# One block for key, query and attention stages: the barrier between them removed, three heads' queries moved to the end, the rotation tables built earlier

**Profile.** One profiled execution on the slowest core, in us unless ns is written; L12 is line 12 of the kernel. 1 busy time (PEld: TensorE's weight loads), 2 busy tenths in 40 slices (PEclk: granted clock), 3 DMA queues, 4 the chain that ended last, 5 costly groups with the idle time before them and its releaser, 6 DMA issues. The chain is left out here.

```text
span 5153.0 us, 68479 instructions; the slowest of 8 cores (5142.9 to 5153.0 us)
## 1 busy us (share of the span) xinstructions
PE 4859.2 (94%) x23314; PEld 2240.0 (43%) x23314; DVE 2862.9 (56%) x3514; ACT 1658.4 (32%) x2009; POOL 376.9 (7%) x398
## 2 busy tenths in 40 slices
PE   6999799999399999995999999999999987999999
PEld 3444344444144444443444444444444443444444
DVE  4642566666276677556766666666666544332310
ACT  3400366666388888663211111111111110000000
POOL 1121222222000000130000000000000000000000
PEclk9999899999699999997999999999999988999999
DMA  7541477776756555345755765555665335555533
GB/s 183 164 86 55 118 199 197 197 197 185 165 192 196 193 184 190 133 148 157 196 168 163 165 163 149 165 169 163 166 162 149 115 114 209 195 185 191 197 136 106
DMA packets 355091, 845.73 MB, mean 164 GB/s; under 512 B 94016, under 2 KB 159936, under 8 KB 303296
## 3 DMA queue, kind: packets, MB, share of 16 engines
q1 hardware_dynamic: 314864, 757.41, 48.3%
q0 software_dynamic: 21456, 50.38, 5.3%
q10 hardware_dynamic: 18432, 33.56, 2.2%
HBM read 715.44 MB, written 159.38 MB: 170 GB/s over the span
## 5 line engine op out<-in xcount | busy, mean ns | idle before, releaser
L1047 PE MATMUL ps<-ctxT,wgt 128*128 128x512 bf16 x4096 | 927.2, 379 | 33.6 <-DVE wut L1088 33.6
L1054 PE MATMUL ps<-ctxT,wut 128*128 128x512 bf16 x4096 | 925.8, 379 | 0.0
L1222 PE MATMUL ps<-wds,hq 128*128 128x512 fp8e4 x4096 | 888.3, 380 | 36.2 <-DMA wds<-wdtd 29.6
L343 PE MATMUL ps<-xT,wh 128*128 128x512 bf16 x3072 | 695.4, 379 | 0.0
L805 ACT ACTIVATE E<-ps,g_negB 128x1024 bf16<-128x1024 f32 (+3 forms) x640 | 615.0, 986 | 203.4 <-PE ps L700 199.0
L1222 PEld LDWEIGHTS ps<-wds,hq 128*128 128x128 bf16 x4096 | 401.6, 98 | 522.8 <-issue 42.2
L1047 PEld LDWEIGHTS ps<-ctxT,wgt 128*128 128x128 fp8e4 x4096 | 401.0, 98 | 517.9 <-issue 35.8
L1054 PEld LDWEIGHTS ps<-ctxT,wut 128*128 128x128 fp8e4 x4096 | 400.8, 98 | 483.3
L718 PE MATMUL ps<-E,vb 128*128 128x512 bf16 (+3 forms) x1280 | 434.1, 347 | 51.3 <-DMA vb<-vd 40.6
L326 PE MATMUL ps<-wv,xT 128*128 128x512 bf16 x2048 | 452.0, 382 | 0.7 <-DMA wv<-WvT 0.7
L343 PEld LDWEIGHTS ps<-xT,wh 128*128 128x128 bf16 x3072 | 297.7, 98 | 334.3 <-issue 2.4
(11 more groups left out here) (135 smaller groups left out, 4021.8 us busy)
## 6 DMA issues: line engine op xcount, KB each, us to landing
wa_t<-wgT SPq DMA_DIRECT2D x64, 1024.0 KB, 6.8
wt<-wdT SPq DMA_DIRECT2D x64, 1024.0 KB, 5.8
wf<-wgT SPq DMA_DIRECT2D x64, 1024.0 KB, 7.1
wf<-wuT SPq DMA_DIRECT2D x64, 1024.0 KB, 6.7
wf<-wdT SPq DMA_DIRECT2D x64, 1024.0 KB, 5.3
hd<-hb SPq DMA_DIRECT2D x256, 256.0 KB, 3.2
hst<-hd SPq DMA_DIRECT2D x64, 1024.0 KB, 6.0
wds<-wdtd SPq DMA_DIRECT2D x128, 512.0 KB, 4.4
```

What stands on the lines that cost most here:

```text
L343: mm = T.matmul(pb[2 + u % 4], wh[g % 3][:, ic * 128:(ic + 1) * 128], xT[:, at:at + 512], start=(ic == 0), stop=(ic == NIC - 1))
L1047: mm = T.matmul(pb[i % 4], wgt[fw % 2][:, at:at + 128], ctxT[:, (w * NIC + ic) * 512:(w * NIC + ic + 1) * 512], start=(ic == 0), stop=(ic ...
L1054: mm = T.matmul(pb[4 + i % 4], wut[fw % 2][:, at:at + 128], ctxT[:, (w * NIC + ic) * 512:(w * NIC + ic + 1) * 512], start=(ic == 0), stop= ...
L1222: mm = T.matmul(pb[base + tb], hq[w % 2][:, f * 512 + tb * 128:f * 512 + (tb + 1) * 128], wds[n % 3][:, c8 * 512:(c8 + 1) * 512], start=(f ...
```

**Timings so far.**

| | before |
|---|---|
| time, median of 3 runs | 5158.59 us (5155.39 to 5594.6) |
| profiled execution: its time / its span | 5154.55 / 5153.0 us |
| TensorE matmul busy | 4859.2 us, 94% |
| VectorE / ScalarE / GpSimd busy | 2862.9 / 1658.4 / 376.9 us |
| DMA over the span | 845.73 MB, mean 164 GB/s |
| granted clock, 8 cores | 0.975 to 0.976 |

**Task.**

```python
x = L0_attn_x                                   # (4, 4096, 2048) f32
x = x + attention(layernorm(x))                 # 16 heads of 128, causal, rotary tables
x = x + ffn(layernorm(x))                       # quantised gate, up, down; d_ffn 8192

q, k, v = split(x @ Wq.T + bq), split(x @ Wk.T + bk), split(x @ Wv.T + bv)
q, k = rope(q, cos, sin), rope(k, cos, sin)     # pairs (0::2, 1::2), cos/sin of pos * freqs
scores = where(causal, q @ k.T / sqrt(128), -1e30)
out = softmax(scores) @ v @ Wo.T + bo

scale = clip(mean(abs(w)), 1e-5)                # one scale for each of the three ffn weights
wq = clip(round(w / scale), -1, 1) * scale
```

**Modification.** The first two blocks become one, and each engine's program of the second follows its program of the first. The last three heads' query units come after all key units, so the last 12 units read only the first half of `xT`; the buffers of q, k, v, the exponentials and `rec` lie in the second half, and `Wo` in the space of the first stage's small buffers. The q, k and v of heads 0 and 1 are issued after the store of unit 181 of 0 to 191, on the same queue as the stores and the weight loads. The bound of heads 0 to 12 is computed at unit 168, the rest at the end. `table(16..31)` is called in the value pass. `Wv`'s second column group and `bvb` are loaded after its first has landed, and the constants are waited for later.

```diff
-    tabC = [rest("tabC0", 16384, [128, OWN], F32), rest("tabC1", 0, [128, OWN], F32)]
-    wa_t = [rest(f"wa_t{i}", 32768 + 8192 * i, [128, D], F32) for i in range(2)]
+    tabC = [rest("tabC0", 16384, [128, OWN], F32), rest("tabC1", 32768, [128, OWN], F32)]
+    wa_t = [rest(f"wa_t{i}", 8192 - 8192 * i, [128, D], F32) for i in range(2)]
...
-    NU = 12 * NH
+    UNITS = [(h, w, key) for h in range(NH - 3) for key in (True, False) for w in range(8 if key else 4)]
+    UNITS += [(h, w, True) for h in range(NH - 3, NH) for w in range(8)]
+    KEYS = len(UNITS)
+    UNITS += [(h, w, False) for h in range(NH - 3, NH) for w in range(4)]
+    NU = len(UNITS)
...
-    Wo = nc.alloc_sbuf_tensor_at("Wo", [128, NH * D], BF16, offset=XBASE + 65536)
-    kb = [rest(f"kb{i}", 8192 * i, [128, S], BF16) for i in range(2)]
+    Wo = rest("Wo", 12128, [128, NH * D], BF16)
+    kb = [half(f"kb{i}", 0 + 8192 * i, [128, S], BF16) for i in range(2)]
...
+    BOUND = stored(FIRST - 1) + 12
+    LASTM = [stored(FIRST - 1), NU]
...
         @block.sync
         def _(Y):
...
+            def head_load(h):
                 sl = h % 2
-                if h >= 2:
+                if h < 2:
+                    Y.wait_ge(t_kq, KEYS)
+                else:
                     Y.wait_ge(t_qk, PER * (h - 1))
+                for i in range(4):
+                    Y.wait_ge(m_ro[i], 16 * len(range(i, stored(h), 4)))
                 Y.dma_start(qb[sl][:], d_qT.ap()[h]).then_inc(m_q[sl], 16)
                 Y.dma_start(kb[sl][:], d_kT.ap()[h]).then_inc(m_k[sl], 16)
...
+            Y.wait_ge(m_wv[0], 64)
+            Y.dma_start(bvb[:], d_bvb.ap()).then_inc(m_bv, 16)
...
-            Y.wait_ge(t_v, NVU - 32)
+            Y.wait_ge(t_v, NVU)
...
+                if u == KEYS + 1:
+                    for i in range(4):
+                        Y.wait_ge(m_vs[i], 16 * (NVU // 4))
+                    head_load(0)
+                    head_load(1)
+            nwa = NWA
+            Y.wait_ge(a_wa, NWA)
+            for k in range(2):
+                Y.dma_start(wt[k][:], wa_src(nwa + k)).then_inc(m_wt[k], 16)
+            for h in range(NH):
+                for k in range(6 * h, 6 * h + 6):
+                    if k + 2 < 6 * NH:
                         Y.wait_ge(v_wa, k + 1)
                         Y.dma_start(wt[k % 2][:], wa_src(nwa + k + 2)).then_inc(m_wt[k % 2], 16)
+                if h + 2 < NH:
+                    head_load(h + 2)
...
         @block.gpsimd
...
             wv_load(0)
-            wv_load(1)
...
+            G.wait_ge(m_wv[0], 64)
+            wv_load(1)
...
+            for i in range(4):
+                G.wait_ge(m_ro[i], 16 * len(range(i, NU, 4)))
+            G.wait_ge(v_nm, NU)
+            G.wait_ge(v_negB, 2)
             for part in range(4):
                 rows = d_Wo.ap()[part * 512:(part + 1) * 512, :].rearrange("(c p) o -> p c o", p=128)
...
         @block.tensor
...
+                if i == 1:
+                    T.wait_ge(v_t1, NU)
...
+                if i == 0:
+                    T.wait_ge(v_nm, NU)
...
         @block.scalar
...
+            def bounds(part):
+                cols, both = HEADS[part]
+                A.wait_ge(v_bnd, 2 * part + 1)
+                A.activation(both, both, AF.Ln).then_inc(a_bnd, 1)
+                A.wait_ge(v_bnd, 2 * part + 2)
+                A.activation(nrm[:, 2 * NH:3 * NH][:, cols], nrm[:, 2 * NH:3 * NH][:, cols], AF.Exp, bias=0.0,
+                             scale=0.5).then_inc(a_bnd, 1)
...
+                if u == BOUND:
+                    bounds(0)
...
         @block.vector
...
-            V.wait_ge(m_c, 16 * 6)
-            V.wait_ge(g_const, 4)
...
                 if 66 <= n < 66 + 25:
                     chain(n - 66)
+                if 96 <= n < 112:
+                    table(n - 80)
                 n += 1
...
-                if u == 4:
-                    for b in range(16, 32):
-                        table(b)
```

More of the change, by code:

```diff
@@ L158, in build @@
     m_id = sem("m_id")
+    m_bv = sem("m_bv")
     m_x = [sem("m_x0"), sem("m_x1")]
@@ L203, in build @@
     NVU = len(VU)
-    NU = 12 * NH
+    UNITS = [(h, w, key) for h in range(NH - 3) for key in (True, False) for w in range(8 if key else 4)]
[3 more added lines that the diff above has]
+    NU = len(UNITS)
+    GROUPS = [(h, key) for h, w, key in UNITS if w == 0]
+    LASTU = [max(u for u in range(NU) if (UNITS[u][0], UNITS[u][2]) == g) + 1 for g in GROUPS]
     wsum = [(0, d_wg, t, c) for t in range(D // 128) for c in range(DF // 2048)]
@@ L212, in wa_src, with column, stored @@
         return wd.ap()[ti * 128:(ti + 1) * 128, c * 2048:(c + 1) * 2048]
[L214 to L221, removed]
+    def column(u):
+        h, w, key = UNITS[u]
+        return 12 * h + w + (0 if key else 8)
+    def stored(h):
+        return max(u for u in range(NU) if UNITS[u][0] == h) + 1
+    ctxT = nc.alloc_sbuf_tensor_at("ctxT", [128, NW * NIC * 512], BF16, offset=XBASE)
@@ new lines, in half @@
+    def half(name, off, shape, dt):
+        return nc.alloc_sbuf_tensor_at(name, shape, dt, offset=XBASE + 65536 + off)
+    Wo = rest("Wo", 12128, [128, NH * D], BF16)
+    kb = [half(f"kb{i}", 0 + 8192 * i, [128, S], BF16) for i in range(2)]
+    vb = [half(f"vb{i}", 16384 + 8192 * i, [128, S], BF16) for i in range(2)]
+    qb = [half(f"qb{i}", 32768 + 4096 * i, [128, OWN], BF16) for i in range(2)]
+    NE = 6
+    Eb = [half(f"E{i}", 40960 + 2048 * i, [128, 1024], BF16) for i in range(NE)]
@@ new lines, in build @@
+    wt = [half("wt0", 57344, [128, D], F32), rest("wt1", 0, [128, D], F32)]
+    rec = [half(f"rec{i}", 53248 + 2048 * i, [128, 512], F32) for i in range(2)]
+    nrm = rest("nrm", 72960, [128, 3 * NH], F32)
+    xr = [half(f"xr{i}", 8192 * i, [128, D], F32) for i in range(2)]
+    x1b = [half(f"x1b{i}", 16384 + 8192 * i, [128, D], F32) for i in range(2)]
+    yb = half("yb", 32768, [128, D], F32)
+    xi = [half(f"xi{i}", 40960 + 4096 * i, [128, D], BF16) for i in range(2)]
+    dump = half("dump", 49152, [128, D], BF16)
@@ new lines, in build @@
+    bob = half("bob", 57344, [128, D], F32)
+    sw = [rest(f"sw{i}", 8192 + 64 * i, [128, NTB], F32) for i in range(8)]
+    tot = rest("tot", 8704, [128, 3], F32)
+    m_k = [sem("m_k0"), sem("m_k1")]
+    m_q = [sem("m_q0"), sem("m_q1")]
+    m_v = [sem("m_v0"), sem("m_v1")]
+    m_wt = [sem("m_wt0"), sem("m_wt1")]
+    v_bnd = sem("v_bnd")
+    a_bnd = sem("a_bnd")
+    v_negB = sem("v_negB")
+    t_qk = sem("t_qk")
+    a_exp = sem("a_exp")
+    v_mask = sem("v_mask")
+    t_pv = sem("t_pv")
@@ new lines, in build @@
+    v_rec = sem("v_rec")
+    v_ctx = sem("v_ctx")
+    m_wo = sem("m_wo")
+    m_bo = sem("m_bo")
+    m_xr = [sem("m_xr0"), sem("m_xr1")]
+    g_xb = sem("g_xb")
+    v_tot = sem("v_tot")
+    t_tot = sem("t_tot")
+    v_own3 = sem("v_own3")
+    t_o = sem("t_o")
+    v_x1 = sem("v_x1")
+    m_x1 = [sem("m_x10"), sem("m_x11")]
+    a_own3 = sem("a_own3")
+    a_sum = sem("a_sum")
+    v_var = sem("v_var")
+    a_rs = sem("a_rs")
+    v_sh = sem("v_sh")
+    a_y = sem("a_y")
+    v_sc = sem("v_sc")
@@ new lines, in build @@
+    a_t = sem("a_t")
+    v_xi = sem("v_xi")
+    t_xi = sem("t_xi")
+    a_xe = sem("a_xe")
+    v_xe = sem("v_xe")
+    PAIRS = [(h, t, j) for h in range(NH) for t in range(4) for j in range(4 * t + 4)]
+    NP = len(PAIRS)
+    PER = 40
+    FIRST = NH - 3
+    HEADS = [(slice(0, FIRST), nrm[:, 0:2 * NH].rearrange("p (a h) -> p a h", a=2)[:, :, 0:FIRST]),
+             (slice(FIRST, NH), nrm[:, 0:2 * NH].rearrange("p (a h) -> p a h", a=2)[:, :, FIRST:NH])]
+    BOUND = stored(FIRST - 1) + 12
@@ L223, in build, with first_col, group_end, columns @@
+    LASTM = [stored(FIRST - 1), NU]
+    ENDS = [4, 12, 24, 40]
+    LAG = 3
+    WAT = [14, 16, 26, 28, 34, 36]
+    def first_col(i):
+        h, t, j = PAIRS[i]
+        return 128 * max(0, j - 4 * t)
+    def group_end(b):
+        return PER * (b // 4) + ENDS[b % 4]
+    def columns(tile, c0, n):
+        return tile.rearrange("p (a q) -> p a q", a=2)[:, :, c0:c0 + n]
     with nc.Block() as block:
@@ L225, in _ @@
         def _(Y):
+            def head_load(h):
+                sl = h % 2
+                if h < 2:
+                    Y.wait_ge(t_kq, KEYS)
+                else:
+                    Y.wait_ge(t_qk, PER * (h - 1))
+                for i in range(4):
+                    Y.wait_ge(m_ro[i], 16 * len(range(i, stored(h), 4)))
+                Y.dma_start(qb[sl][:], d_qT.ap()[h]).then_inc(m_q[sl], 16)
+                Y.dma_start(kb[sl][:], d_kT.ap()[h]).then_inc(m_k[sl], 16)
+                if h >= 2:
+                    Y.wait_ge(t_pv, PER * (h - 1))
+                for part in range(4):
+                    src = d_v.ap()[part * 1024:(part + 1) * 1024, h * 128:(h + 1) * 128]
+                    Y.dma_start(vb[sl][:, part * 1024:(part + 1) * 1024].rearrange("p (kb d) -> p kb d", kb=8),
```

(177 more changed lines are left out.)

231 lines of the change are left out of this document (26 added, 205 removed).

**Predicted.** TensorE was taken to bound the kernel, the change acting on its idle stretches. 60 + 28 + 3 + 3 - 14 = 80 us saved gave 5078 us, range 5045 to 5112.

**After the run.** Run time went down by 1.4%.

| | before | changed |
|---|---|---|
| undisturbed executions | 5155.39 and 5158.59 us | 5087.46 and 5090.94 us |
| ratio, 95% interval | | 0.9861 (0.983 to 0.9892) |
| median of all four | 5369.53 us | 5294.43 us |

A forecast was written before the change was run, and what follows sets the result against it.

The forecast's parts named there:

- the waits between the stages: At the barrier, TensorE's 73 us wait for head 0's keys and values goes, both heads loading earlier; gives back 60 us.
- the table calls: Key stage: TensorE's one 28.0 us wait for a norm maximum behind sixteen table calls goes entirely, as VectorE has room in the value pass.
- the clock: Behind the barrier and key-stage waits: about 3 us of low clock goes too.
- the start: At the start, wv1 and bvb no longer compete with wv0, but all bytes are still needed soon: 3 us gained.
- new stalls: Last twelve units: 5.2 MB of head loads, 30 us at 173 GB/s, precede a store needed some 15 us later; 14 us lost.
- remaining latency: After the last query unit: swaps, VectorE steps, squares, norm product, table load and bound steps stay, 13 us until first exponentials.
- its way to a slower kernel: Head loads block stores and weights, late Wo starves ffn weights behind VectorE's masks; both cost over 80 us more: 5170 us.

**Why the forecast was nearly right in the sum and wrong in its parts.**

The forecast was 5078 us, from 60 us for the waits between the stages, 28 for the table calls, 3 for the clock, 3 for the start, less 14 for new stalls: 80 us in all. The kernel takes 5087 to 5091 us, 68 us less than before (72 by the ratio). That the sum came so near is in part luck. The waits between the stages gave some 9 us more than forecast; the start went the other way than forecast, and the clock gave nothing back; and two losses, in attention and ahead of the output projection, stood in it at nothing.

**The main cause: head 0's data no longer come in beside Wo.** The gap between the last key/query matmul and the first value product went from 80.6 to 11.8 us on core 6, so it gives 68.8 us (70.0 in the mean of eight cores), as much as the whole change; the other gains and losses nearly cancel. It was forecast at 60, through loading q, k and v under the last query units, and that mechanism holds. What had made the wait long was not shown in the forecast. With the loads of heads 0 and 1 moved behind the last unit and still no barrier, TensorE waited 52.8 us for head 0's values, and the gap was 68.4 us. With Wo's 16.8 MB held back in that kernel, it waited 2.2 us, and the gap was 17.7. So the loads themselves were short; the f32 weight matrix issued beside them stretched them. On core 6, this is how long SyncE was busy issuing the four quarters of one head's values (start, us): head 0's in the kernel before, head 1's with the loads moved behind the last unit, and head 1's with Wo held back too:

```profile
1299.96 58.43 SPq L653 DMA_DIRECT2D vb<-vd  x4
...
1303.24 31.31 SPq L330 DMA_DIRECT2D vb<-vd  x4
...
1275.53 8.34 SPq L330 DMA_DIRECT2D vb<-vd  x4
```

That leaves at most some 12 us to the barrier and its drain. Loading early adds little once Wo is out of the way (11.8 us of gap for 17.7), but holding Wo back alone isn't the cure, for it then stood in the way of head 2 and of the ffn weights, and 31.9 us of TensorE's time were lost some 90 us later (5108.87 us in all, 5090.61 in the changed kernel). The change works because with two heads already on the chip the 80 us that Wo needs fall where less is urgent. The Trainium skill states why two queues can meet (DMA: Bandwidth & Descriptors, section Issuing engines are not separate DMA queues): transfers started by ScalarE, SyncE and GpSimd end on the same 16 DMA engines and interleave. By that rule, the trace agrees: Wo was on GpSimd's queue and the values on SyncE's, and TensorE's wait for the values was 2.2 us without Wo and 52.8 with it.

**The gap's size was missed by 9 us.** I subtracted 13 us of remaining latency from 73 us of waits. The old gap held those waits and its own latency, 80.6 us together, so the 11.8 us that remain should have been taken from 80, not from 73.

**Tables: right.** Forecast 28 us, for taking sixteen table calls out of the key stage. With these calls alone put back, the kernel took 5117.13 and 5122.91 us, 26.5 to 32 us more, and a wait of 27.7 us came back. The value pass, where they now stand, did not get longer by them (534.6 us with them, 534.3 without).

**The stall on the stores: it came, at about the forecast size, but not by the forecast's arithmetic.** Forecast 14 us, from 30 us of transfer at 173 GB/s in front of a store. With the same loads spread over ten units, behind each unit's store, the kernel took 5077.07 us, 13.5 less than with all twelve in one go, and its key stage was 11.8 us shorter in the mean of eight cores. It was the order in the queue and not the bytes: spread, the DMA moved 303 GB/s in the last 23 us and TensorE idled 0.16 us of them. What stood in front of the store was 21.5 us of issuing (1228.7 to 1250.2 us), while the DMA moved 293 and then 256 GB/s; the 173 GB/s were taken from a stretch in which Wo came in, and don't hold here.

**The start: the step that failed in its sign.** Forecast 3 us gained, since Wv's first group would land without rivals. It does, and the first value unit begins about 8 us sooner. But SyncE now waits for that landing before it issues token tile 2. Core 6, in the changed kernel:

```profile
24.43 5.96 PE L475 MATMUL ps<-wv,xT 128*128 128x512 bf16 x16 [3.18 <-DMA wv<-WvT]
...
27.26 18.74 SPq L341 DMA_DIRECT2D xb<-xkv  x3
...
39.41 2.47 DVE L703 BATCH_NORM_STATS2 ln<-xb 128x6 f32<-128x512 f32 x4 [22.34 <-DMA xb<-xkv]
```

Before, SyncE began to issue these tiles at 13.99 us, now at 27.26. VectorE waits 22.3 us for the tile, and TensorE 16.4 for what follows from it. The value pass ended 5.5 us later than before (534.6 us for 529.0, mean of eight cores); with the old order of the loads it ended at 529.9 and the kernel took 5083.48 us for 5090.61, in one execution.

**The clock: 3 us were forecast, and they did not come.** The mean granted clock rose from 0.976 to 0.981, but most of what went is time at the lower level (1.2 GHz, 634 ns for a matmul of 512 columns that takes 379 at 2.4 GHz) in which TensorE idled anyway. What costs is the matmuls that run at that level. On core 6, around the key stage's wait and the gap, 32 ran so before (9 from 530 to 620 us, 23 from 1230 to 1400) and 51 in the changed kernel (all from 1230 on). There the granted clock falls after each of three pauses of TensorE: after the stall on the stores (0.81 from 1260 to 1273 us), in the gap that is left (0.74) and after the wait for a mask (0.83 from 1320 to 1340). At 0.26 us for each of the 19 more matmuls, I estimate up to 5 us lost where 3 were to be gained; they are contained in the stages' times above.

**Two terms were put at nothing.** First, attention is 6.2 us longer on core 6, 7.5 in the mean. TensorE waits 5.2 us for a mask, behind a sum of ffn weights whose load ran beside Wo with the DMA at a share of 1.02. The forecast had this chain only as its way to a slower kernel, with 80 us and more. In the kernel that loaded heads 0 and 1 last, where Wo came in before the pairs began, attention took 753.5 us on core 6, as before. Second, 8.8 us on core 6 go ahead of the output projection, 3.8 in the mean, where two steps of three elements took 4.4 and 4.5 us instead of 0.16 each, while GpSimd added two rows of 2,048. None of the eight cores of before showed this; in the changed kernel three had two steps long and a fourth had one. Those four are the four cores with the longest spans (5083.7 to 5089.1 us, the other four 5070.3 to 5078.0), so it adds some us to the kernel's time. That it is a matter of which engine starts first and not of the layout is supported, though not tested by itself: it fell on cores 1, 2, 4 and 6 in another execution of the same kernel and on differing cores in each variant, and on core 6 GpSimd's first add started 0.06 us after the last of the three steps began in the kernel before, and 0.14 us ahead of the first of them in the changed one. There is one profile of before, so its eight clean cores may be chance.

On core 6 the terms read 69 + 16 - 5 - 6 - 9 - 3 = 62 us for 61.2 measured, where 16 is the tables' 28 less the stall's 12, and the last 3 lie behind the output projection, unexplained.

**What to carry to other kernels.**

A wait at a stage border that names a small transfer may be caused by a large one that no one needs yet: ask what else is issued at that moment, and hold it back or bring the small one forward; then look where the large one lands instead. Loads put on a queue that also carries stores should go out one by one between them, since the ring of buffers behind the stores (four units here) is soon shorter than the row of loads. A wait put in front of a queue, as at the start, delays everything behind it on that queue, also what had nothing to do with it.

**What the runs showed of the hardware that was not expected.**

Small VectorE steps were blocked by GpSimd. A `tensor_scalar` over 128x3 f32 in SBUF, 0.16 us alone, took 4.38 and 4.47 us when GpSimd's f32 `tensor_tensor` of 4.5 us had begun 0.1 us earlier; begun 1 us later, it cost nothing. On another core the add began 0.02 us ahead of the second of three such steps, and that one took 4.49 us. The Trainium skill (SBUF — State Buffer, section Who interferes with whom) names it: a VectorE `tensor_scalar` in a two-port mode and a GpSimd operation share a port pair, and whichever starts first holds it for its whole instruction. The trace agrees, down to the length: each long step ends where one add ends. The step between the two long ones took 0.15 us; it began as the first add ended, so it may have slipped in ahead of the second, which no run here tests. The second of the three steps can be blocked too, as the 4.49 us above show.

How long SyncE is busy issuing a load depended on what was still under way. The four quarters of a head's values (256 KB each, in rows of 256 bytes), issued one behind the other, kept it for 8.76 us, about 2.2 us each, in the changed kernel; issued one at a time between stores, a quarter took 0.44 to 1.44 us; beside Wo, in the kernel before, the four took 58.43 us. A megabyte of ffn weights took 0.39 us just before the changed kernel's row of loads. In that row the DMA was at a share of 0.97 to 0.98, so these runs don't separate the queue's own limit from full DMA engines. They do show that everything behind such a row waits for its issue.
